# The causal mask of the query-major scores: from a TensorE product to VectorE's maximum instruction

### What does this kernel compute?

```python
scores = jnp.einsum('bhqd,bhkd->bhqk', q_full, k_full) * scale
causal = jnp.tril(jnp.ones((T, T), dtype=bool))
scores = jnp.where(causal[None, None], scores, -jnp.inf)
probs = jax.nn.softmax(scores, axis=-1)
y = jnp.einsum('bhqk,bhkd->bhqd', probs, v)
...
x = x + _L1_attn_ref(xn, ...) + _L1_ffn_ref(xn, ...)
```

### What does the change do?

The query-major pass has no mask product: the last score product of a bank closes it. The mask tile of this pass is now 256 wide, 128 columns of zeros and then the triangle. `maxima` issues one `tensor_tensor_reduce` for each head in place of one `tensor_reduce` for each bank: it adds the mask to the head's scores, writes the sum back to the bank and accumulates the maximum. The key-major pass keeps its mask product.

```diff
-        maskq = sb("maskq", [P, P], BF16, c1)
+        maskw = sb("maskq", [P, SEQ], BF16, c1)
...
                     for n, h in enumerate(heads):
                         o = ring[j % 2][:, n * width:(n + 1) * width]
-                        pe.matmul(o, qT[0:SLOT, h, i * P:(i + 1) * P], kT[0:SLOT, h, 0:width], start=n == 0, stop=False,
-                                  skip_group_check=True)
-                    on_diagonal(ring[j % 2], len(heads), i * P, maskq).then_inc(s_s, 1)
+                        mm = pe.matmul(o, qT[0:SLOT, h, i * P:(i + 1) * P], kT[0:SLOT, h, 0:width], start=n == 0,
+                                       stop=n == len(heads) - 1, skip_group_check=True)
+                    mm.then_inc(s_s, 1)
...
             def maxima(nb, *fills):
+                if nb == 0 and fills[0] == 0:
+                    v.wait_ge(s_const, 16 * 9)
                 for j in fills:
                     v.wait_ge(s_s, 12 * nb + j + 1)
                     f = FILLS[j]
                     i = 0 if f < 4 else 1
                     nh = 4 if i == 0 else 2
                     h0 = 4 * f if i == 0 else 2 * (f - 4)
-                    v.tensor_reduce(mx[:, i, h0:h0 + nh], ring[j % 2][:, :].rearrange("p (n k) -> p n k", n=nh),
-                                    AX.X, ALU.max).then_inc(s_mx, 1)
+                    width = (i + 1) * P
+                    for n in range(nh):
+                        o = ring[j % 2][:, n * width:(n + 1) * width]
+                        last = v.tensor_tensor_reduce(out=o, in0=o, in1=maskw[:, SEQ - width:], scale=1.0, scalar=MASKED,
+                                                      op0=ALU.add, op1=ALU.max,
+                                                      accum_out=mx[:, i, h0 + n:h0 + n + 1])
+                    last.then_inc(s_mx, 1)
```

More of the change, by code:

```diff
@@ L531, in small_in @@
                           (gb[:, :], cols), (bout[:, :], bo), (spreadf[:, :], spread_c),
-                          (ident[:, :], identb_c.bitcast(BF16)), (maskq[:, :], mask_c[0].bitcast(BF16)),
-                          (maskk[:, :], mask_c[1].bitcast(BF16)))[i]
+                          (ident[:, :], identb_c.bitcast(BF16)), (maskw[:, :], mask_c[0].bitcast(BF16)),
+                          (maskk[:, :], mask_c[1][:, P:].bitcast(BF16)))[i]
                 sp.dma_start(t, src).then_inc(s_const if i else s_bc, 16)
@@ L2499, in _layouts @@
     bf16 = lambda c: (c.view(np.uint32) >> 16).astype(np.uint16)
-    masks = np.zeros((2, P, P), f)
-    masks[0][np.triu_indices(P, 1)] = MASKED
-    masks[1][np.tril_indices(P, -1)] = MASKED
+    masks = np.zeros((2, P, SEQ), f)
+    masks[0, :, P:][np.triu_indices(P, 1)] = MASKED
+    masks[1, :, P:][np.tril_indices(P, -1)] = MASKED
     route_c = np.zeros((P, R_COLS), f)
```

### What does the profiler show before the change?

How to read it: one execution, slowest core, us unless ns; L and a number is a source line. 1 busy time by engine, 2 the same in 40 slices (tenths; PEclk the granted TensorE clock), 3 DMA queues, 4 the chain that set the end, 5 groups by cost and what they waited for, 6 DMA issues and landing times.

```text
span 703.1 us, 12732 instructions
## 1 busy us (share of the span) xinstructions
PE 660.4 (94%) x4396; PEld 526.2 (75%) x4396; DVE 489.0 (70%) x954; ACT 389.7 (55%) x691; POOL 365.0 (52%) x303
## 2 busy tenths in 40 slices
PE   7999999998989899999999999999999999999996
PEld 4777777887978777777777777777777777776774
DVE  6989877678665767774858595584958486568655
ACT  4654433555546644836755572765475385448173
POOL 3334668866656451653736274546446263326463
PEclk9999999999989999999999999999999999999999
DMA  8566846898964855120034030005203000302100
GB/s 309 181 204 218 289 165 196 306 302 251 285 226 161 289 172 193 35 57 2 1 107 105 2 76 17 1 12 140 59 17 77 1 2 31 90 2 62 30 2 31
DMA packets 66802, 82.72 MB, mean 118 GB/s; under 512 B 7090, under 2 KB 50354, under 8 KB 66738
## 3 DMA queue, kind: packets, MB, share of 16 engines
q1 hardware_dynamic: 63156, 73.39, 33.1%
q0 software_dynamic: 3072, 8.39, 3.7%
q10 hardware_dynamic: 512, 0.13, 0.1%
HBM read 40.34 MB, written 28.84 MB: 98 GB/s over the span
## 4 chain that ended last, share of the span: by engine, by line
PE 63%; DVE 11%; ACT 10%; issue 7%; SPq 4%; POOL 2%; DMA 2%; ACTq 1%; POOLq 0%; DVEq 0%
PE acc L658 5%; PE acc L660 4%; PE acc L659 4%; PE ring L658 3%; PE pm L660 3%; PE pm L658 3%; PE pm L659 3%; PE ring L660 3%; PE ring L659 3%; PE ring L1025 3%; PE pv L658 2%; PE ring L1019 2%; PE pv L660 2%; PE pv L659 2%; SPq L621 2%
## 5 line engine op out<-in xcount | busy, mean ns | idle before, releaser
L1626 POOL TENSOR_TENSOR hl<-hf,hh 128x512 fp32r<-128x512 f32 (+1 forms) x76 | 101.8, 1341 | 206.0 <-ACT hh L1306 205.8
L1306 ACT ACTIVATE hh<-hf 128x512 fp32r<-128x512 f32 (+1 forms) x76 | 47.5, 629 | 77.3 <-DVE hf L2196 63.4
L658 PE MATMUL acc<-hh,wh 128*128 128x512 f32 (+1 forms) x168 | 72.0, 428 | 3.0 <-POOL hl L1626 3.0
L2260 DVE TENSOR_REDUCE mx<-ring 128x2 f32<-128x512 f32 (+1 forms) x96 | 61.5, 682 | 8.2 <-PE ring L1025 8.2
L660 PE MATMUL acc<-hl,wh 128*128 128x512 f32 (+1 forms) x168 | 66.6, 396 | 0.0
L659 PE MATMUL acc<-hh,wl 128*128 128x512 f32 (+1 forms) x168 | 66.3, 395 | 0.0
L2196 DVE TENSOR_TENSOR hf<-hf,pv 128x512 f32<-128x512 f32 x64 | 43.5, 680 | 27.9 <-PE pv L660 26.3
L1779 POOL TENSOR_TENSOR pl<-act,ph 128x512 f16<-128x512 f32 x32 | 42.6, 1331 | 28.9 <-ACT ph L1521 26.0
L1498 ACT ACTIVATE hf<-pm 128x512 f32<-128x512 f32 x56 | 33.4, 596 | 39.4 <-PE pm L660 33.2
L658 PE MATMUL pv<-xh,wh 128*128 128x512 f32 x128 | 53.5, 418 | 0.0
L660 PE MATMUL pv<-xl,wh 128*128 128x512 f32 x128 | 50.8, 397 | 0.0
(11 more groups left out here) (301 smaller groups left out, 2029.2 us busy)
## 6 DMA issues: line engine op xcount, KB each, us to landing
w4s<-w4hl SPq DMA_DIRECT2D x16, 512.0 KB, 4.2
ws<-qs SPq DMA_DIRECT2D x12, 512.0 KB, 5.1
qT<-qp SPq DMA_DIRECT2D x96, 64.0 KB
kT<-kp SPq DMA_DIRECT2D x96, 64.0 KB
xs<-yg SPq DMA_DIRECT2D x2, 2944.0 KB, 13.9
ys<-act SPq DMA_DIRECT2D x22, 256.0 KB, 4.2
stage<-w SPq DMA_DIRECT2D x8, 608.0 KB, 5.3
xh<-xs SPq DMA_DIRECT2D x12, 256.0 KB, 3.5
```

The lines of the kernel that those rows point to most:

```text
L658: pe.matmul(o, w_hi, x_hi, start=first, stop=False, skip_group_check=True)
L1306: a.activation(h_parts(n)[0][0:rows, :], hf[0:rows, n % 2, :], ACT.Copy).then_inc(s_hh, 1)
L1626: return pool.tensor_tensor(dst, src, hi.bitcast(F32), ALU.subtract)
L2260: v.tensor_reduce(mx[:, i, h0:h0 + nh], ring[j % 2][:, :].rearrange("p (n k) -> p n k", n=nh), AX.X, ALU.max).then_inc(s_mx, 1)
```

### How long did it take before?

| what | before |
|---|---|
| median time | 705.62 us |
| profiled execution: time, and its span | 704.94 us, 703.1 us |
| TensorE products busy | 660.4 us (94%) |
| TensorE weight loads busy | 526.2 us (75%) |
| VectorE busy | 489.0 us (70%) |
| ScalarE busy | 389.7 us (55%) |
| GpSimd busy | 365.0 us (52%) |
| TensorE's share of the chain that ended last | 63% |
| VectorE's share of that chain | 11% |
| the maxima (96 instructions) | 61.5 us busy |
| VectorE idle before them, for a score bank | 8.2 us |
| mean granted TensorE clock | 0.994 of full speed |

### What was predicted before the run?

TensorE was taken to bound the second layer, with VectorE almost as full; +7 us and -2.5 us, with a possibly dearer fused instruction, were put at +5.5 us, giving 711 us, 8 times in 10 between 699 and 724.

### What happened to the run time?

The edit cost 0.98% of the run time.

The changed kernel took 713.44 us (median of 10 runs, 710.56 to 715.90) against 706.11 us for the kernel before, measured beside it (10 runs, 703.93 to 710.66): ratio 1.0098, 95% interval 1.0072 to 1.0125, about 7 us slower. The profiled execution took 712.1 us with a span of 710.3 us, at a mean granted clock of 0.995 (before 0.994).

What follows compares the result with a forecast made beforehand.

Steps and rivals of the forecast that it cites:

- two terms of the sum: Second layer's score stages: +7 us where VectorE is almost as full as TensorE, -2.5 us over four batches where it is not.
- What is taken from TensorE: Query-major mask products, four of 0.22 us and eight of 0.11 us: 1.8 us per batch, 14 us over eight batches.
- What VectorE gets: Maxima of each score bank in two or four instructions instead of one: some 3 us more per batch, 24 us over the kernel.
- the middle between 2.1 us and 3.7 us: VectorE's added time per batch: 2.1 us without an estimated 50 ns per accumulated result, 3.7 with it, taken as some 3.
- The full stage: VectorE becomes the limit; its 1.2 us idle absorbs part, TensorE's turn comes about 2 us later in three or four batches: +7 us.
- The slacker stage: Next batch's score stage: banks come back later, so TensorE keeps only some 0.6 of its 1.8 us: -2.5 us over four.
- The other side: VectorE's extra time falls into idle time after the maxima, TensorE keeps most of 14 us: near 696 us; faster by over 0.5%: 0.20.

### Why the prediction held, and which of its steps did not

The forecast was 711 us, slower, with 699 to 724 as its range; 713.44 us was measured. The direction and the mechanism held: VectorE's slower maxima cost more than TensorE's missing products give back. The size came out in part by luck. Of the two terms of the sum, one was 2.6 us too high and the other 5.0 us too low, with the wrong sign.

Some words for what follows. The query-major scores are filled by TensorE into two banks in turn; a bank holds four heads (128 keys) or two heads (256 keys), and a batch has four banks of the first kind and eight of the second. Each of four token groups has two score stages, one per batch, from the first score product to the turn, in which TensorE transposes the negated maxima. In the first stage VectorE is almost as full as TensorE, the second is the slacker one. Groups are counted from 0.

**The main cause of the loss.** VectorE's maxima of a bank take 1.0 us (four heads) or 0.77 us (two heads) in place of 0.60, and TensorE has to wait for them, both to refill a bank and for the turn. That VectorE's instructions are the cause is shown by keeping TensorE's mask products and changing VectorE's instructions alone: the kernel took 716.05 us against 705.28, 10.8 us more. Leaving the mask out altogether with VectorE's old reduction gave 700.44 us, 4.8 us less. The change does both and costs 7.3 us: VectorE's loss minus the little that TensorE can keep. The waits stand in the traces: with the change TensorE's score products wait for the maxima 11.4 us, 25 times, where it was 0.2 us, once.

**What is taken from TensorE (forecast: 14 us in its stream).** Held as the work removed: a 512-column product held the next back 0.22 us and a 256-column one 0.12 us. That it would not all come out as time was also forecast. Only 4.8 us of it appeared with VectorE unchanged. With the fused instructions in place it was 716.05 - 713.44 = 2.6 us, or 3.5 us by each one's difference to the runs of before beside it, or 2.1 us by the score stages.

**What VectorE gets (forecast: 3 us per batch, 24 us in all).** Held in the sum: steady, the banks cost 4 x 0.40 + 8 x 0.17 = 3.0 us more. In the first stage of group 1 the twelve banks took 2.6 us more between the instructions around them; part of the difference is that the first head of each run is cheaper (0.20 and 0.35 us). The forecast got there from the middle between 2.1 us and 3.7 us, and one of its parts was off: instructions back to back hide 0.08 us each (a reduction recorded with 0.68 us took 0.60, a fused one recorded with 0.33 took 0.25), not the 0.045 us assumed. The 50 ns assumed for the accumulated result fit the fused instruction's extra over a plain reduction of one head (0.25 against 0.20 us, 0.38 against 0.33), though that difference also holds the mask operand and the write back. With that result counted the forecast had 1.16 and 0.84 us for a bank, and 1.0 and 0.77 were measured.

**The full stage (forecast: the turn of the maxima 2 us later in three or four batches, +7 us).** Right in mechanism, too large: the four first stages grew by 1.04, 1.22, 1.29 and 0.89 us, +4.4 us. In group 1 VectorE does limit the stage, with 16.99 of 17.18 us busy. From the first maximum to the turn its path grew by 1.2 us: +2.6 for the maxima, -0.8 for idle time that it lost (the forecast counted 1.2), and -0.6 that was not forecast. Of this, 0.35 us is the bf16 cast of the maxima behind them, which took 0.49 us and not 0.84, and 0.2 us is slack: the turn followed VectorE's last instruction by 0.25 and not 0.45 us. The forecast had read the opposite of this slack, that the turn already waited 0.37 us for VectorE. That figure is the idle time of the weight load. In the kernel before, VectorE's last instruction ends 0.26 us ahead of the turn, and the turn starts 0.33 us behind TensorE's product before it:

```profile
392.54 0.19 DVE L2266 SCALAR_TENSOR_TENSOR nm<-mx,nm 128x32 bf16<-128x32 f32 x1
```

```profile
392.66 0.40 PE L660 MATMUL pm<-xl,wh 128*128 128x512 f32 x1
392.99 0.29 PE L1032 MATMUL ring<-ident,nm 128*32 128x128 bf16 x2
```

Where the turn does wait, in seven stages of the changed kernel, VectorE's last instruction ends 0.05 us ahead of it. In seven of the eight stages of before it ended 0.15 to 0.31 us ahead: TensorE's own stream set the turn, and VectorE had a little room.

**The slacker stage (forecast: TensorE keeps 0.6 us per batch, -2.5 us).** This is the step that failed, with the wrong sign: the second stages grew by 0.62, 0.65, 0.62 and 0.65 us, +2.5 us. The forecast called the stage slacker because VectorE has nearly 5 us free in it. But the free time lies ahead of other instructions (in the changed kernel 1.9 us ahead of the low part of the attention output, where it waits for ScalarE, and 0.55 us ahead of the layer norm's centring, the subtraction of the mean), and the last four banks come without any: behind the centring, and right ahead of the turn. Two lines of VectorE's timeline of the kernel before show the four reductions and the next instruction:

```profile
433.04 2.57 DVE L2260 TENSOR_REDUCE mx<-ring 128x2 f32<-128x512 f32 x4
435.64 0.18 DVE L2264 TENSOR_SCALAR nm<-mx 128x32 bf16<-128x32 f32 x1
```

and in the changed kernel the same stretch runs from the first fused instruction to the same cast:

```profile
436.71 0.42 DVE L2265 CUSTOM_DVE_ANT_0 ring<-ring,maskq 128x256 f32<-128x256 f32 x1
...
439.73 0.14 DVE L2265 DVE_READ_ACCUMULATOR2_ANT mx<- 128x1 f32 x1
439.90 0.18 DVE L2271 TENSOR_SCALAR nm<-mx 128x32 bf16<-128x32 f32 x1
```

2.60 us became 3.19 us, and only 0.12 us of the 0.59 was hidden, by the turn following sooner. From the first score product to the centring the stage grew by another 0.18 us (11.84 to 12.02): there TensorE's shorter stream and its new waits (0.60 us at the second two-head bank of the batch) about balanced.

Two further runs bear this out. With the fused instructions on the two-head banks alone, which include the last four, the stretch of the last four banks is 3.19 us and the part up to the centring 0.2 us shorter than before. With them on the four-head banks alone the last four banks take 2.60 us as before, and the part up to the centring is 0.3 us longer. In both the stage of group 1 grew by 0.3 us. The second stage of the last group has no next layer norm in it; it grew by 0.65 us too, and this account does not cover it.

**What no run decided.** How the loss divides between VectorE's total work and the return of the single banks is only bounded. Fused instructions on the two-head banks alone gave 707.34 us, on the four-head banks alone 708.38, which excludes that the four-head banks, whose maxima take 2.0 us a pair, carry it all. In the score stages, read from one profile each, the four-head banks cost more (3.5 against 1.6 us), but about 1 us of that can be the shorter cast of the other kernel, 0.49 us in place of 0.84.

**The other side (forecast as 696 us, with most of TensorE's 14 us kept).** Even without any mask on either engine the kernel took 700.44 us, so 696 us is below what removing the products brought with VectorE's reductions left as they were.

### What carries over to other kernels?

Where two engines pass a small ring of banks back and forth, work taken from the fuller engine can be worth much less than its own length: here a third of it, 4.8 of 14.7 us, even before anything was moved. Price the move from start to start, per bank, and then look at where the receiving engine's idle time lies: idle time that stands ahead of some other wait is no room for the instruction that the next engine waits for. Read from the products themselves, and not from the weight loads, whether an engine really waits. And an instruction per head in place of one per bank pays a cost for each head: plain reductions split by head cost 2.7 us here, before the fused instruction cost anything of its own.

### What did the runs show of the hardware beyond that?

The accumulator read of a fused maximum is listed with 137 ns, 35.0 us in all, but starts together with the next operation, and the fused head as a whole costs only 0.05 us more than a plain reduction of the same head. Adding the durations of its two records (322 + 137 ns for 128 keys) would nearly double the true 0.25 us.

The cast of 32 maxima to bf16 is 0.84 us in the first stages before, 0.18 us in the second ones, and 0.49 us in the first ones of the changed kernel, for the same shape. In the first stages it goes with the instruction that takes the two-head banks' maxima just ahead of it: 0.84 us with the fused instruction on the four-head banks alone, 0.49 with it on the two-head banks alone, 0.70 with plain reductions split by head. Why was not tested.
